# A transformer layer on one core: the fourth update of a root search placed ahead of the local attention's bias and maximum on the vector engine

**Profile.** The page is one execution under the profiler, slowest core; times in us unless marked ns, Lnnn a source line. Parts: engine busy times, 40 slices in busy tenths (PEclk is TensorE's granted clock), DMA queues, the critical chain, the costliest instruction groups (busy, mean ns, idle before and its releaser), DMA issues.

```text
span 614.3 us, 13782 instructions
## 1 busy us (share of the span) xinstructions
PE 485.2 (79%) x4664; PEld 396.6 (65%) x4664; DVE 369.4 (60%) x1467; ACT 356.3 (58%) x1147; POOL 177.3 (29%) x285
## 2 busy tenths in 40 slices
PE   0834677789769779778987976759899997999992
PEld 0522465566656667566665755648788996999992
DVE  1356788859967967995995897876047341112110
ACT  0358889687768787968777877865314320111110
POOL 4040432502422330360252233442023531222221
PEclk9967689659668777975966977769999997999997
DMA  8010170100010010039900000130459451693223
GB/s 277 16 44 1 43 267 19 43 3 10 1 46 10 2 45 3 11 89 305 291 7 3 12 0 2 56 115 2 147 185 372 110 142 32 177 293 52 35 37 85
DMA packets 38249, 52.03 MB, mean 85 GB/s; under 512 B 3953, under 2 KB 31857, under 8 KB 38161
## 3 DMA queue, kind: packets, MB, share of 16 engines
q1 hardware_dynamic: 21584, 23.15, 13.2%
q10 hardware_dynamic: 11808, 18.88, 9.2%
q0 software_dynamic: 4784, 9.12, 6.4%
HBM read 35.40 MB, written 16.79 MB: 85 GB/s over the span
## 4 chain that ended last, share of the span: by engine, by line
PE 42%; DVE 21%; ACT 17%; POOL 10%; issue 6%; DMA 1%; SPq 1%; POOLq 0%; ACTq 0%; DVEq 0%
ACT junk L668 12%; PE bank L1160 7%; PE bank L1170 7%; DVE junk L798 5%; PE bank L495 4%; PE bank L467 4%; PE bank L1312 4%; PE bank L1323 3%; POOL e L934 2%; POOL guess L909 2%; PE bank L564 2%; DVE st_scores L785 2%; PE bank L480 2%; PE bank L514 2%; POOL lists L1282 2%
## 5 line engine op out<-in xcount | busy, mean ns | idle before, releaser
L668 ACT ACTIVATE junk<-scores,u_it 128x256 bf16<-128x256 f32 x440 | 217.0, 500 | 19.6 <-POOL u_it L913 11.4
L798 DVE SCALAR_TENSOR_TENSOR junk<-scores,u_it,blank 128x256 bf16<-128x256 f32 x200 | 86.5, 480 | 3.1 <-POOL u_it L913 3.1
L668 ACT ACTIVATION_READ_ACCUMULATOR junk<-scores,u_it 128x1 f32 x440 | 84.9, 193 | 0.0
L1176 ACT ACTIVATE scores<-bank 128x512 f32<-128x512 f32 x24 | 14.3, 597 | 80.0 <-PE bank L1160 80.0
L434 PE MATMUL bank<-wv,ctxT 128*128 128x256 f32 x128 | 46.1, 538 | 8.9 <-ACT scores L605 8.9
L785 DVE BATCH_NORM_STATS2 st_scores<-scores 128x6 f32<-128x256 f32 x128 | 43.3, 411 | 10.2 <-ACT scores L605 9.4
L434 PEld LDWEIGHTS bank<-wv,ctxT 128*128 128x128 f32 x128 | 35.3, 283 | 21.5 <-ACT scores L605 14.0
L375 POOL TENSOR_SCALAR ve<-mv 128x1 f32<-128x1 f32 x24 | 5.7, 237 | 143.8 <-DVE mv L369 143.6
L392 PE MATMUL bank<-ident,xn 128*128 128x128 f32 x74 | 17.0, 328 | 35.8 <-DVE xn L381 31.5
L605 ACT ACTIVATE scores<-bank 128x512 f32<-128x512 f32 x64 | 34.1, 606 | 13.0 <-PE bank L448 12.9
L448 PE MATMUL bank<-kT,q_bd 32*128 32x256 f32 x256 | 33.8, 474 | 9.5 <-ACT kT L600 8.3
(11 more groups left out here) (190 smaller groups left out, 1071.1 us busy)
## 6 DMA issues: line engine op xcount, KB each, us to landing
lists<-blank SPq DMA_DIRECT2D x1, 9540.0 KB, 37.6
ctxT<-in_ctxT SPq DMA_DIRECT2D x8, 512.0 KB, 4.1
wup<-in_upT ACTq DMA_DIRECT2D x4, 1024.0 KB, 5.2
wdn<-in_downT ACTq DMA_DIRECT2D x4, 1024.0 KB, 8.7
wup<-in_upT POOLq DMA_DIRECT2D x2, 1024.0 KB, 8.2
wdn<-in_downT POOLq DMA_DIRECT2D x2, 1024.0 KB, 11.0
scores<-in_upT ACTq DMA_DIRECT2D x2, 1024.0 KB, 5.6
scores<-in_downT ACTq DMA_DIRECT2D x2, 1024.0 KB, 9.1
```

The source lines that it names most:

```text
L668: last = act.activation(junk[:, b, j, :], s_sb[i][:, b, j, :], ACT.Relu, bias=u_it[:, it, b, j:j + 1], accum_out=f_it[:, it, b, j:j + 1])
L798: last = dve.scalar_tensor_tensor(out=junk[:, b, j, :], in0=s_sb[i][:, b, j, :], scalar=u_it[:, it, b, j:j + 1], in1=zeros, op0=ALU.add, o ...
```

**Old kernel.**

| what | before |
|---|---|
| time, median of 3 | 613.79 us (613.65 to 615.39) |
| profiled execution: its time, its span | 616.49 us, 614.3 us |
| granted clock of PE, mean of the span | 0.839 |
| busy: PE, DVE, ACT, POOL | 79%, 60%, 58%, 29% |
| share of the chain that ended last: PE, DVE, ACT, POOL | 42%, 21%, 17%, 10% |
| of it, the subtraction e on POOL (L934) | 2% |
| starts of e in passes 2, 3, 5, 6, 7 | 109.82, 161.46, 263.79, 314.58, 364.38 us |

**Computes.**

```
x = x + cross_attention(layernorm(x), ctx)   # 16 heads, 256 keys, sparsemax
x = x + local_attention(layernorm(x))        # window of 7 keys, softmax
x = x + experts(layernorm(x))                # the best 2 of 8 experts, gelu

sparsemax(s) = max(s - tau, 0), tau such that the row sums to 1
local: kw, vw = (k @ Wlat)[window], (v @ Wlat)[window]
       softmax(q . kw / sqrt(16)) @ vw
```

**Patch.** In the order of DVE's pass, update3 (of tile p-1) and windows (of tile p-2) change places. Nothing else changes; DRAIN and the other engines' orders stay.

```diff
     "DVE": """
         B:tau F:stats M:sums00 F:norm B:weights0 M:sums01 M:sums02 M:update0 B:weights1 F:queries M:sums10 M:sums11
         M:sums12 M:update1 M:sums20 C:proj B:out M:sums21 B:norm2 C:norm3 M:sums22 M:update2 B:qkv M:sums30 M:sums31
-        M:sums32 B:latent F:start0 B:windows M:update3 C:logits M:sums40 B:sum2 F:start1 M:sums41 M:sums42 F:v0
+        M:sums32 B:latent F:start0 M:update3 B:windows C:logits M:sums40 B:sum2 F:start1 M:sums41 M:sums42 F:v0
         M:update4 M:general F:v1""",
```

**Outcome.** The edit cost 0.79% of the run time.

The changed kernel takes 619.69 us (median of 4, 618.49 to 621.19), the kernel before 614.59 us in the same comparison: ratio 1.0079, 95% interval 1.0055 to 1.0104. It is slower by 5.1 us, where 9.2 us were forecast. In a second comparison, the one that the first four experiments share, the same two kernels took 621.78 and 615.85 us, ratio 1.0104 (1.0082 to 1.0127).

The account below looks back on a forecast made before the run. The prediction took a chain crossing the engines once per pass as the bound, not any engine's busy time. Six passes losing about 1.5 us each gave 613.8 + 9.2 = 623.0 us, range 619.5 to 625.5.

Parts of the forecast that it names:

- What bounds the kernel there: Where the change acts, one chain per pass through DVE, POOL and ACT sets the time, not how busy any engine is.
- The delay of one pass: DVE idles 0.7 us, then updates for 1.9; e begins 1.4 us later; each of six passes loses about 1.5 us.
- two branches that come out alike: POOL's e begins near 265.2 us; PE's later logits move ACT's last score copies to 266.1; exponential near 267.25, not 265.7.
- The vanished stretch of the update's operation: DVE's L846, 1.92 us beside e, should be short again, without gain because DVE's next sum waits for the exponential.
- The sum: Whole kernel: six passes lose about 1.5 us each, 613.8 + 9.2 = 623.0 us; the drain only moves along.
- The other side: Vanished 1.92 us stretch, POOL's 1.36 us slack and unseen later slack cover the delay: about 613.5 us; within 0.3%, chance 0.05.

Follow-up runs that it names:

- the first four experiments: Changed kernel with only maximum behind update, 618.31 us; kernel before with PE's logits waiting for update, 619.97; changed kernel with last score products before logits, 619.95; changed kernel repeated, 621.78.

**Why the prediction was right in its place and wrong in its sum.**

**What bounds the kernel there: right.** The prediction took a chain across the engines as the bound: DVE's statistics, POOL's starting values and subtraction, ACT's exponential, the fifth evaluation. Every delay of the exponential was passed on undiminished to what follows it; the flag product, with which PE begins its next turn of work, started 8.97 us after the exponential of pass 5 in the kernels before and after and in all the others, so that it was still 1.64 us late in the changed kernel.

**The delay of one pass: right.** It said that DVE would idle 0.7 us and that the update would then hold back bias and maximum, e beginning 1.4 us later and the exponential near 267.25 instead of 265.7. Measured: DVE idled 0.66 us, e began at 265.19 instead of 263.79, the exponential at 267.36 instead of 265.72. It gave two branches that come out alike, through POOL and through PE's logits and last score products; both are real. With only PE's branch late (its logits made to wait for the update) the kernel took 619.97 us, with only POOL's late (the last score products put ahead of the logits) 619.95 us, against 615.85 us before and 621.78 us with both; in each of the two the exponential of pass 5 came 1.5 us later in its pass, as with both. Summed over the six passes the changed place costs 9.1 us (60.6 us instead of 51.5 from the local scores to the exponential). The small addition that wasn't foreseen, the subtraction e lasting 2.14 us instead of 1.90, was hidden by the copies, which ended 0.03 us later than e.

**The vanished stretch of the update's operation: half right.** The prediction said that this operation, 1.92 us beside e, would be short again. It went to 0.17 us, and nothing came of it, as was said. But the stretch moved: one of DVE's operations of the fifth evaluation (L798) now runs beside e and takes 2.11 us instead of 0.48, once in each of the six passes, and DVE's busy time stayed as it was, 369.4 and 369.7 us.

**The sum: wrong, and here the prediction failed.** It took 6 passes times 1.5 us as the change of the whole time, 9.2 us, and with it all other parts of a pass as unchanged: PE's clock has no term in it, which puts it at nothing without a reason. Measured were 5.1 us (619.69 against 614.59 us; the ratio 1.0079 on 613.79 us makes 618.6, below the range's 619.5) and 5.9 us in the second comparison (621.78 against 615.85 us). The main cause of the measured outcome is therefore twofold: the update ahead of bias and maximum delays the exponential by 1.3 to 1.8 us in each of six passes, 9.1 us, and PE's granted clock gives 5.2 to 6.7 us of it back (parts of the passes that the change doesn't touch: 258.1 and 256.8 us after, 263.3 and 263.5 us before). The passes together so grew by 2.6 us in the first pair of profiles and by 3.75 us in the second. After the flag product PE's clock is at 1.2 GHz; it rose to 2.4 GHz after 13.7 us in seven of eight middle passes (3 to 6) of two executions of the kernel before, and after 10.2 us in all eight of the changed kernel. That this is the clock and not slack elsewhere shows within one kernel: the one middle pass of the kernel before with the short stretch took 41.19 us for its untouched part, as in the changed kernel (41.02 to 41.15 us in passes 4 to 6), and the other passes 4 to 6 took 42.18 to 42.40 us. PE's products are on the chain in these 3.4 us: eight of them took 1.16 us instead of 2.08, and the delay shrank from 1.60 to 0.80 us between 285.3 and 294.9 us. The page of the kernel before had the sign of it, a clock that goes between 5 and 9 tenths in the slices of the passes, and a mean of 0.839.

Why the short stretch comes with the longer pass is only partly settled. It isn't that PE's work was pushed together: with e alone late, PE's values' products stood where they had been, PE was idle for 2.19 us ahead of the flag product as before, and the clock came back all the same. It came back with every delay of 1.5 us. With only the maximum behind the update the delay was 0.59 us, the clock came back in only one of four middle passes, and 1.1 us of 3.5 were returned (618.31 us). The products between the flag product and the rise are the same in all of them; what differs is where the clock's fall lies against them: in pass 5 the clock fell 1.5 us after the flag product's start before (276.2 and 274.69) and 1.9 us after it in the changed kernel (278.2 and 276.33). Over passes 3 to 6 of seven profiled executions of five kernels every fall of at most 1.5 us led to the long stretch and every one of 1.7 us or more to the short one. Why the line lies there isn't shown, and no run moved the fall alone.

**The other side** named 613.5 us by slack in later waits of the chain. There was no such slack, but its form was right: something later in the pass gave time back, only it was the clock.

**What stays open.** In profiled executions the spans are 614.3 and 614.7 us before, 616.3 and 619.7 us after. Of the 5.0 us between the second pair, 3.75 us arise in passes 2 to 7 (318.8 instead of 315.0 us) and 0.16 in the drain, but 1.1 us lie ahead of pass 2's local scores, where both kernels have the same order; in the first execution of the changed kernel that part was 0.6 us shorter than in the second of the kernel before. So about a microsecond of the difference between single executions isn't the change's. And the 2.6 and 3.75 us of the passes fall short of the 5.1 and 5.9 us between the medians; where the rest arises in the executions without a profile isn't shown.

**What to carry to other kernels.**

When a step that waits is placed ahead of one that is ready, add up what stands behind the ready one on other engines: here a bank of PSUM and a maximum, on two branches, and undoing either alone saved no more than a third of the loss (4.1 us were left of 5.9, with intervals that overlap). Where PE's clock changes between its levels inside the repeated part, a delay per pass isn't a delay of the whole: take the local delay as the upper end, and read from the rows what the PE work on the chain costs at either level, since a shift of 1.5 us moved the change of level by 3.4 us here.

**What the runs showed of the hardware.**

An operation of DVE with two tensors in SBUF and POOL's e held each other up: L846, with 16 elements a row, took 1.92 us beside e (1.90 us) and 0.17 us without it; after the change L798 took 2.11 us beside e where it takes 0.48 us alone, and e itself, which began at 265.19 us while another L798 of 265.10 us was running, took 2.14 us. The same L846 (262.05 us) was not slowed beside POOL's power operation of 1.65 us (L909, 260.96 us). The Trainium skill, "SBUF — State Buffer", section "SBUF: two separate sides", says that the two engines share a pair of ports that one of them holds for a whole instruction while the other is blocked; the 1.92 us beside 1.90 us agree; the 0.17 us beside L909 do not, that POOL operation didn't block.
